# Written tables for the order inside each group, ScalarE's own steps and the output copies, with chunk banks that go round across batches

## The chip, the cores and the metric

The program runs on one core of a Trainium2 chip. The metric is device time in microseconds (us) of that core, from the first to the last instruction with what lies around it; a measurement is the median of several runs. Engines: TensorE (PE; PEld is its weight load), VectorE (DVE), ScalarE (ACT), GpSimd (POOL), and SyncE (SP), which issues most DMAs. PSUM has eight banks of 128 x 512 float32.

## The reference

One adaLN transformer layer on `x` of 4 x 1024 x 128, with 16 heads of 8 and a top-1 mixture of 8 experts:

```python
h = layernorm(x) * (1 + ca) + sa
Q, K, V = heads(h Wq^T + bq), heads(h Wk^T + bk), heads(h Wv^T + bv)
scores = Q K^T / sqrt(8) + lambda * (tanh(Q) J) tanh(K)^T        # causal
x = x + ga * (softmax(scores) V Wo^T + bo)
h = layernorm(x) * (1 + cb) + sb
e = argmax(h centroids^T); alpha = sigmoid(h . centroids[e])
y = h + relu(ln_e(h) W1e^T + b1e) W2e^T + b2e
x = x + gb * (alpha * y + (1 - alpha) * h)
```

`sa ... gb` come from a small conditioning vector of each batch.

## The kernel before

**Stages.** A start of some 80 us loads and prepares weights and batch 0. Then comes the attention, to about 601 us: 4 batches of 4 groups of 4 heads, so 16 groups, numbered 0 to 15 through all batches and 0 to 3 in each. Last come 46 tiles of 128 rows through the experts. The bodies of the attention are called `first` (batch 0), `middle` (batches 1 and 2) and `last` (batch 3). The batch's index is that of the attention; "batch 1's first group" is group 4.

**A group.** Q and K with their tanh terms are split in three bfloat16 parts each; a "stack" of 96 rows per head holds the products' terms, so that one matmul gives float32-like scores. A group has 12 units (a half of 512 queries by a block of 128 keys; the first half has units 0 to 3, the second 4 to 11) of 4 heads, that is 48 *slots*. At slot n TensorE makes score tile n (L1304, and L1308 for the causal corner) into one of three banks, ScalarE takes its exp (L1054) into the ring `PT` of four units, and TensorE later multiplies four exps of a unit with the values (`products`, L1273, float32, eight matmuls a unit, all into bank 7). When the units of a half are done, ScalarE copies bank 7 into `OT` (`evacuate`, L1035) and SP stores it in `o_raw`. Four banks are left for everything else.

**Chunks.** The softmax needs each row's maximum beforehand. It comes from 22 *chunks* `m0` to `m21` a group, made up to two groups ahead: TensorE computes a block of scores (L1233, L1238) into one or two of the four banks (`maximum`), VectorE reduces it (L1723 or L1730). Chunk 21 closes a group's maxima; item `T` turns them into a row of the stack (VectorE, L1708 to L1401), which SP stores (`send_maxima`) ahead of the group's slot 0. Chunk 0 is the one that waits until the stacks of its group have been loaded (`stack_in`, 12 DMAs of L409).

**Other items.** `P` items prepare the next batch in group 0: transposition X, projections Q, K, V and the term J, each in two halves. X, Q, K, J are taken out of their bank by ScalarE, V by VectorE (`projected`, four additions, L1401, into `VA`; V0 first waits until all four `load_values` of the batch at hand are in, `values_in`). `R` items belong to the batch before: O0 and O1 (output projection, L1181), H0 and H1 (transposition), S (expert scores), C (places). `D` items are steps of VectorE alone, such as `denominators`, `attended` (numerators times reciprocals, which SP loads), `stats_x0`, `best`, `place` and `stats_b`, the row statistics of batches 2 and 3.

**Who runs in which order.** Every engine runs its program in order and waits for semaphores. TensorE works the items of a slot behind the slot's score, and then the products due at that slot. VectorE takes the items in the same order and D items where they stand in the list. ScalarE takes, behind an exp, the P halves of that slot, then its own steps (`norm_rows`: normalised rows of the next batch; `tanh_q`, `first_q`, `tanh_k`, `first_tanh_k`, `first_k`, `first_j`: parts for GpSimd; `norm_x`, `norm_h`, `sigmoid` for the batch before), then the copies of bank 7. GpSimd splits the parts (`split`, three steps a tensor, in the order Q, tanh K, K, J), once runs `later_rows` (22 small steps, L735 to L749, on the statistics of batches 2 and 3), and makes the rows for the experts. The first row step of batch 2 waits for `later_rows`.

**SP's program** in `first`: store of the first half of group 0, maxima, parts of Q; the store of group 0's second half; in group 1 the other parts, both halves of group 1, and behind the store of the second half the loads of batch 1's groups 0 and 1 (12 stack loads and one of values each). In `middle`: in group 1 first the reciprocals for the batch before (`load_reciprocals`, which waits until GpSimd has split K, as it overwrites K), then as above.

**The order now.** The chunks of a group run in the order of their numbers: `SEQ` lists chunks 6 to 21 of the next group, chunks 0 and 1 of the one after, T, and chunks 2 to 5. `schedule` inserts P, R and D items at places given in 33rds of the list, and `PLACES` gives each item its slot. ScalarE's own steps are put by formulas (`act_steps`), the copies behind unit 5 (first half) and unit 1 of the next group (second half). `banks` deals out the four banks by turns, anew for each body, so that the first item on each bank in a batch waits until all earlier reductions are done (`freed`).

Of the kernel before, what the change touches and what calls it, by code (L numbers as in the profile page):

```python
# [46 lines left out]
def build(nc, x, Wq, bq, Wk, bk, Wv, bv, Wo, bo, J, lam, cent, gamma, beta, W1, b1, W2, b2, c, wmod, out):  # L47
    ctx = ExitStack()
    with ctx:
# [184 lines left out]
        POST_AT = {0: ((12, "D", "denominators"),),  # L234
                   1: ((14, "D", "attended"), (16, "R", "O0"), (17, "D", "stats_x0"), (18, "R", "O1"), (20, "D", "stats_x1")),
                   2: ((15, "R", "H0"), (16, "R", "H1"), (17, "D", "stats_h0"), (18, "D", "stats_h1"), (20, "R", "S")) +
                      tuple((22 + n, "D", ("best", n)) for n in range(6)) + ((28, "D", "weigh"),),
                   3: ((2, "R", "C"),) + tuple((4 + n, "D", ("place", n)) for n in range(3))}
        NORMS_AT = dict(middle=dict(x=(2, 0), h=(3, 0)), last=dict(x=(1, 2), h=(2, 0)))

        POST_LAST = {0: ((10, "D", "denominators"), (24, "D", "attended"), (26, "R", "O0"), (27, "D", "stats_x0"), (28, "R", "O1"),
                         (29, "D", "stats_x1")),
                     1: tuple((at + 1, kind, k) for at, kind, k in POST_AT[2]), 2: POST_AT[3] + ((9, "D", "pads"),), 3: ((0, "D", "table"),)}

        STATS_AT = {2: ((13, "D", ("stats_b", 2)),), 3: ((13, "D", ("stats_b", 3)),)}
# [1644 lines left out]
```

How the kernel before makes its waits and increments, by code:

```python
        @block.sync  # L422
# [1 line left out]
            sp.dma_start(X[:, 0:TB, :], x[0].rearrange("(t p) d -> p t d", p=P)).then_inc(x_in[0], 16)  # L424
            for n, w in enumerate((Wq, Wk, Wv, Wo)):
                sp.dma_start(wraw[:, n, :], w).then_inc(w_in, 16)
            sp.dma_start(wm[:, :], wmod).then_inc(w_in, 16)
            sp.dma_start(Jr[:, :], J.rearrange("h r c -> (h r) c")).then_inc(j_in, 16)
            for b in range(1, B):
                sp.dma_start(X[:, b * TB:(b + 1) * TB, :], x[b].rearrange("(t p) d -> p t d", p=P)).then_inc(x_in[b], 16)
            def ones(r):
                sp.dma_start(stacks[KROWS:MROWS, r, 1, :, :], onesb[0:(MROWS - KROWS) * 32, :]).then_inc(first_ones if r < 2 else ones_ok, 16)
            sp.wait_ge(consts_ok, 1)
            ones(0)
            ones(1)
            sp.dma_start(W1r.rearrange("p (e c) d -> p e (c d)", e=E), W1.rearrange("e (p c) d -> p e (c d)", c=FC)).then_inc(w1_in, 16)
# [15 lines left out]
            def send_maxima(g, index):  # L453
                sp.wait_ge(max_used, index + 1 + MB_)
                sp.dma_start(stacks[KROWS:MROWS, g, 0, :, :].rearrange("r h (t q) -> r (h t) q", t=TB), mrow[HG * TB:P, :]).then_inc(m_in, 16)
# [1 line left out]
            def store_half(b, g, half):  # L458
                sp.wait_ge(ot_ok, (b * NG + g) * 2 + half + 2)
                sp.dma_start(o_raw[bass.ds(b, 1), g, :, half * HALF:(half + 1) * HALF].rearrange("a p q -> (a p) q"),
                             OT[:, half, :]).then_inc(ot_out[half], 16)
```

## Time and profile before

| what | us |
|---|---|
| median of 3 runs (727.50 to 730.58) | 729.98 |
| the profiled execution | 726.89 |
| its span, first to last instruction | 725.1 |
| TensorE, VectorE, ScalarE, GpSimd busy | 652.2, 541.5, 497.1, 256.6 |

The profiled execution is 3.1 us under the median. Rows of a timeline give start, duration, engine, line, operation, tiles and count; matmuls overlap at their ends, so the busy time of one is longer than its distance to the next. A stretch is given in us from the span's start.

### The profile page before, as it was taken

The page shows a single profiled execution, that of the slowest core. Times are in us where ns is not written, and L with a number is a line of the kernel's source. Part 1 is how long each engine was busy: PE and PEld are TensorE (multiplying, and loading weights), DVE is VectorE, ACT ScalarE, POOL GpSimd, SP SyncE. Part 2 cuts the span into 40 slices and gives each one's busy share as a digit, 9 for nine tenths or more (in the row PEclk, how much of TensorE's full clock was granted, in tenths as well). Part 3 has the DMA queues.
Part 4 walks back from the last instruction along what each step waited for, and adds up shares of the span by engine and source line. Part 5 has one row for each costly group of instructions (what it writes and reads, how often), then busy time and mean ns, then how long its engine had stood idle before and what let it go on. Part 6 is the DMA issues. An engine that isn't in the chain of part 4 may idle for free.

```text
span 725.1 us, 15082 instructions
## 1 busy us (share of the span) xinstructions
PE 652.2 (90%) x5199; PEld 347.9 (48%) x5199; DVE 541.5 (75%) x1248; ACT 497.1 (69%) x1182; POOL 256.6 (35%) x340
## 2 busy tenths in 40 slices
PE   3658899999999989999999899998999999898793
PEld 2344335444444444444444444443544328887693
DVE  6969667988976789887667888868888703898452
ACT  1522388867889866777988487976677888657581
POOL 2004717500201753614139234220271302466643
PEclk9977699999999999999999999999999999999997
DMA  8466661415403250624405234516222656423400
GB/s 228 132 215 226 273 187 46 160 60 164 126 17 118 77 187 2 190 79 157 129 15 163 101 97 127 168 63 174 76 73 76 197 168 178 133 83 107 145 28 10
DMA packets 56211, 89.86 MB, mean 124 GB/s; under 512 B 11025, under 2 KB 26925, under 8 KB 55880
## 3 DMA queue, kind: packets, MB, share of 16 engines
q1 hardware_dynamic: 50484, 79.01, 34.9%
q0 software_dynamic: 3392, 7.90, 3.0%
q10 hardware_dynamic: 2260, 2.00, 0.9%
q8 instruction: 42, 0.69, 0.4%
q14 instruction: 33, 0.27, 0.1%
HBM read 50.07 MB, written 36.86 MB: 120 GB/s over the span
## 4 chain that ended last, share of the span: by engine, by line
PE 58%; DVE 13%; DMA 8%; POOL 7%; ACT 4%; issue 4%; SPq 4%; ACTq 1%; DVEq 0%; POOLq 0%
PE PS L1304 15%; PE PS L1273 14%; PE PS L1233 12%; PE PS L1366 3%; PE PS L1355 3%; DVE PS L1723 3%; PE PS L1308 3%; DMA arenaB<-r_den 3%; ACT arenaA L1054 2%; DMA q_parts<-arenaB 2%; DVE arenaB L1401 2%; PE PS L1170 2%; POOL arenaA L712 1%; SPq L409 1%; POOL arenaA L704 1%
## 5 line engine op out<-in xcount | busy, mean ns | idle before, releaser
L1054 ACT ACTIVATE arenaA<-PS 128x512 f32<-128x512 f32 (+3 forms) x768 | 329.9, 497 | 120.9 <-PE PS L1308 79.8
L1723 DVE CUSTOM_DVE_ANT_0 PS<-PS,mask 128x1024 f32<-128x1024 f32 (+3 forms) x256 | 260.6, 1037 | 74.0 <-PE PS L1233 71.9
L1304 PE MATMUL PS<-arenaA 99*128 99x512 bf16 (+3 forms) x768 | 215.6, 331 | 2.6 <-ACT arenaA L1054 1.0
L1233 PE MATMUL PS<-arenaA 96*128 96x512 bf16 (+3 forms) x768 | 194.9, 336 | 12.0 <-DVE block_max L1730 3.6
L1273 PE MATMUL PS<-arenaA,Vs 128*9 128x512 f32 (+3 forms) x1536 | 153.3, 490 | 1.1 <-ACT OT L1035 0.7
L1304 PEld LDWEIGHTS PS<-arenaA 99*128 99x128 bf16 x768 | 72.6, 98 | 165.3 <-ACT arenaA L1054 107.4
L1730 DVE TENSOR_REDUCE block_max<-PS 128x8 f32<-128x1024 f32 (+1 forms) x96 | 100.2, 1044 | 15.5 <-PE PS L1238 15.2
L1308 PE MATMUL PS<-after,identb 128*128 128x128 bf16 x512 | 104.7, 221 | 0.0
L1233 PEld LDWEIGHTS PS<-arenaA 96*128 96x128 bf16 x768 | 67.8, 100 | 71.2 <-DVE maxima L1723 20.5
L871 POOL DMA_INDIRECT out_dram<-arenaA x46 | 46.3, 1006 | 77.0 <-DVE arenaA L1401 73.6
L1104 ACT ACTIVATE arenaA<-PS,b1p 128x128 f32<-128x128 f32 x184 | 52.9, 373 | 25.5 <-PE PS L1355 25.5
L1355 PE MATMUL PS<-arenaA 128*128 128x128 f32 x368 | 50.3, 280 | 7.3 <-DVE arenaA L1846 6.1
L1273 PEld LDWEIGHTS PS<-arenaA,Vs 128*9 128x9 f32 x1536 | 28.5, 89 | 51.9 <-issue 26.1
L1308 PEld LDWEIGHTS PS<-after,identb 128*128 128x128 bf16 x512 | 50.5, 99 | 4.0 <-issue 0.7
L1238 PE MATMUL PS<-identb,after 128*128 128x128 bf16 x256 | 50.7, 226 | 0.0
L1366 PE MATMUL PS<-arenaA 128*128 x368 | 48.7, 276 | 1.6 <-issue 0.9
L1355 PEld LDWEIGHTS PS<-arenaA 128*128 128x128 f32 x368 | 44.6, 191 | 10.9 <-DVE arenaA L1846 10.7
L814 POOL DMA_INDIRECT by_expert<-arenaB,slot x24 | 23.5, 980 | 67.2 <-PE PS L1273 65.7
L1366 PEld LDWEIGHTS PS<-arenaA 128*128 128x128 f32 x368 | 44.7, 192 | 2.2 <-issue 2.1
L683 POOL TENSOR_TENSOR arenaB<-arenaB 128x1024 f32<-128x1024 f32 x12 | 25.6, 2136 | 51.3 <-ACT arenaB L913 45.3
L1723 DVE DVE_READ_ACCUMULATOR2_ANT maxima<- 128x1 f32 x256 | 35.6, 139 | 0.2
L1846 DVE COPY arenaA<-PS 128x128 f32<-128x128 f32 x46 | 12.9, 283 | 27.1 <-PE PS L1346 27.0
(220 smaller groups left out, 690.0 us busy)
## 6 DMA issues: line engine op xcount, KB each, us to landing
arenaA<-k_parts SPq DMA_DIRECT2D x96, 128.0 KB, 2.7
arenaA<-q_parts SPq DMA_DIRECT2D x93, 128.0 KB, 2.6
o_raw<-OT SPq DMA_DIRECT2D x32, 256.0 KB, 2.4
arenaA<-by_expert SPq DMA_DIRECT2D x31, 192.5 KB, 3.5
q_parts<-arenaB SPq DMA_DIRECT2D x18, 256.0 KB, 3.6
k_parts<-arenaB SPq DMA_DIRECT2D x18, 256.0 KB, 3.9
arenaA<-in_L_ffn_W_dram SPq DMA_DIRECT2D x2, 2048.0 KB, 11.4
w_turned<-arenaA SPq DMA_DIRECT2D x2, 2048.0 KB, 7.0
```

The source lines that it names most:

```text
L871: g.indirect_dma_start(out_rows, bass.IndirectOffsetOnAxis(ap=XSI[n % NX][:, TOKEN:GATE], axis=0), YS[:, n % U, :], None, bounds_check=B * ...
L1054: a.activation(PT[:, u % EB, h, off:HALF], PS[:, 4 + n % SB_, off:HALF], ACT.Exp).then_inc(exp_ok, 1)
L1104: last = a.activation(HR[:, n % 3, k * P:(k + 1) * P], PS[:, 3 + n % 2, k * P:(k + 1) * P], ACT.Relu, bias=b1p[:, bass.ds(expert[n] * FC + ...
L1233: last = mm(PS[:, place + c0 // HALF, at:at + c1 - c0], SQ(g, h)[0:KROWS, t * P:(t + 1) * P], SK(g, h)[0:KROWS, c0:c1], start=(at == 0), s ...
L1238: last = mm(diag, after[:, :], identb[:, :], start=False, stop=True, skip_group_check=True)
L1273: last = mm(PS[32 * h:32 * h + VW, 7, off:HALF], Vs[:, g, (kb * HG + h) * VW:(kb * HG + h + 1) * VW], PT[:, u % EB, h, off:HALF], start=(k ...
L1304: last = mm(bank[:, off:HALF], SK(g, h)[0:MROWS, kb * P:(kb + 1) * P], SQ(g, h)[0:MROWS, qc * HALF + off:(qc + 1) * HALF], start=True, sto ...
L1308: last = mm(bank[:, off:off + P], identb[:, :], after[:, :], start=False, stop=True, skip_group_check=True)
L1355: last = mm(PS[:, 3 + n % 2, k * P:(k + 1) * P], W1C[n % 3][:, k * P:(k + 1) * P], XT[:, n % 3, :], start=(k == 0), stop=True, skip_group_ ...
L1366: last = mm(PS[:, 6 + n % 2, 0:D], HR[:, n % 3, k * P:(k + 1) * P], W2T[:, bass.ds(expert[n] * FF + k * P, P)], start=(k == 0), stop=(k == ...
L1723: v.tensor_tensor_reduce(out=src, in0=src, in1=mask[:, S - n:S], scale=1.0, scalar=-3e38, op0=ALU.add, op1=ALU.max, accum_out=maxima[:, pl ...
L1730: v.tensor_reduce(block_max[:, place % 2, heads[0]:heads[-1] + 1, t, 0:t + 1], src.rearrange("p h (c q) -> p h c q", q=P), AX.X, ALU.max). ...
```

## The change

The order inside each group is now written out: `ORDER` has for each body and group a row of (slot, kind, groups ahead, item). Chunks come in any order as long as chunk 0 stands first for its group and chunk 21 last. `VALUES_AT` is a new table of the same kind as before (the slot behind which each unit's products run; 48 and more is the next group). `OUT_AT` gives the slots of the two copies of bank 7 (first half of the group at hand; second half of the one before), and `STEPS_AT` the place of each of ScalarE's own steps as 48 x group + slot. `SEQ`, `schedule`, `act_steps` and `LAG` go. `banks` deals out banks through all four batches in one sequence. SP's and GpSimd's programs, the start and the expert tiles are untouched.

The table before, for comparison, has in `first` group 0 V0 at 32; in group 2 `stats_b` 2 behind 17, chunk 0 of group 4 at 33; in group 3 `stats_b` 3 behind 18. In `middle` group 0 it has X at 17 and 20, Q at 23 and 27, K at 29 and 32, V at 35 and 36, J at 39 and 41, T at 41; `first_tanh_k` behind 41, `first_k` behind 43; in group 1 `attended` behind 21, O0 at 27, O1 at 31; H at 18 and 22 of group 2; row steps at 1, 3, 5 and so on to 15.

```diff
-        BODIES = dict(first=schedule("first", True, STATS_AT, False), middle=schedule("middle", True, POST_AT, False), last=schedule("last", False, POST_LAST, True))
...
+        ORDER = dict(
             first=(
+                ((0, "m", 1, 7), (0, "m", 1, 9), (3, "m", 1, 12), (6, "m", 1, 11), (7, "m", 1, 10), (10, "m", 1, 6), (12, "P", 0, 0),
+                 (14, "P", 0, 1), (15, "m", 1, 8), (17, "P", 0, 2), (18, "P", 0, 3), (19, "m", 1, 14), (20, "P", 0, 4), (20, "P", 0, 5),
+                 (21, "m", 1, 17), (21, "P", 0, 6), (23, "P", 0, 7), (25, "m", 1, 16), (27, "m", 1, 20), (28, "m", 1, 18), (29, "m", 2, 0),
...
+                ((0, "m", 1, 15), (1, "m", 1, 17), (4, "m", 1, 9), (5, "m", 1, 20), (7, "m", 2, 0), (8, "m", 1, 6), (10, "m", 1, 8), (13, "m", 1, 7),
+                 (16, "m", 1, 19), (18, "m", 1, 13), (20, "m", 1, 16), (22, "m", 1, 11), (23, "m", 1, 14), (26, "m", 1, 18), (28, "m", 1, 12),
+                 (29, "m", 1, 10), (32, "m", 1, 21), (36, "D", 0, ("stats_b", 2)), (36, "m", 2, 3), (37, "T", 1, 0), (38, "m", 2, 2),
+                 (39, "m", 2, 4), (42, "m", 2, 1), (45, "m", 2, 5),),
...
+                 (34, "m", 1, 18), (36, "m", 1, 13), (38, "m", 1, 21), (39, "m", 2, 1), (40, "T", 1, 0), (42, "m", 2, 2), (42, "m", 2, 4),
+                 (42, "D", 0, ("stats_b", 3)), (46, "m", 2, 5), (47, "m", 2, 3),)),
             middle=(
+                ((2, "m", 1, 6), (4, "m", 1, 7), (5, "m", 1, 9), (8, "m", 1, 11), (11, "m", 1, 10), (12, "m", 1, 12), (16, "m", 1, 8),
+                 (17, "P", 0, 0), (17, "P", 0, 1), (18, "m", 1, 13), (21, "m", 1, 14), (21, "D", 0, "denominators"), (21, "m", 1, 15),
+                 (25, "P", 0, 2), (25, "P", 0, 3), (25, "m", 1, 19), (28, "m", 1, 16), (29, "m", 1, 18), (29, "P", 0, 4), (29, "P", 0, 5),
...
+                ((1, "m", 1, 11), (5, "m", 1, 8), (7, "m", 1, 7), (9, "m", 1, 17), (12, "m", 1, 12), (13, "m", 1, 15), (16, "m", 1, 13),
+                 (18, "m", 1, 6), (18, "D", 0, "attended"), (21, "m", 1, 16), (22, "R", 0, "O0"), (23, "D", 0, "stats_x0"), (25, "R", 0, "O1"),
...
+            middle=((8, 14, 14, 18, 22, 28, 35, 43, 43, 45, 51, 51),
+                       (12, 19, 19, 19, 30, 31, 38, 43, 43, 44, 44, 53),
...
+        OUT_AT = dict(first=((17, 9), (22, 4), (23, 4), (25, 8)), middle=((19, 5), (22, 9), (22, 9), (28, 5)), last=((15, 0), (26, 12), (19, 6), (26, 4)))
+        STEPS_AT = dict(
+            first=((0, "rows", 0), (0, "rows", 1), (4, "rows", 2), (5, "rows", 3), (5, "rows", 4), (7, "rows", 5), (9, "rows", 6), (9, "rows", 7),
+                 (24, "tanh_q", 0), (25, "first_q", 0), (43, "tanh_k", 0), (46, "first_tanh_k", 0), (47, "first_k", 0), (47, "first_j", 0),),
+            middle=((0, "rows", 0), (8, "rows", 1), (8, "rows", 2), (11, "rows", 3), (11, "rows", 4), (12, "rows", 5), (14, "rows", 6), (14, "rows", 7),
+                 (26, "tanh_q", 0), (26, "first_q", 0), (32, "tanh_k", 0), (32, "first_tanh_k", 0), (42, "first_k", 0), (44, "first_j", 0),
+                 (88, "norm_x0", 0), (89, "norm_x1", 0), (129, "norm_h0", 0), (131, "norm_h1", 0), (138, "sigmoid", 0),),
...
+        def numbered(body):
             groups, n = [], 0
+            for g, row in enumerate(ORDER[body]):
                 items = []
+                for at, kind, ahead, k in row:
+                    items.append((n, at, kind, (g + ahead) % NG, ahead, k))
                     n += kind != "D"
                 groups.append(items)
             return groups, n
+        BODIES = {body: numbered(body) for body in ORDER}
+        BODY_OF = ("first",) + ("middle",) * (B - 2) + ("last",)
...
-        BANKS = {body: banks([(it[2], it[5]) for items in groups for it in items if it[2] != "D"])
-                 for body, (groups, _) in BODIES.items()}
+        every = [((b, it[0]), it[2], it[5]) for b in range(B) for items in BODIES[BODY_OF[b]][0] for it in items if it[2] != "D"]
+        BANKS = dict(zip([it[0] for it in every], banks(every)))
...
+        def freed(b, i):
+            before = BANKS[b, i][1]
+            by_act = lambda m: BY_ACT[BODY_OF[m[0]]][m[1]]
+            dve_was = [m for m in before if m is not None and not by_act(m)]
+            act_was = [m for m in before if m is not None and by_act(m)]
+            dve_value = max(dve_use(BODY_OF[m[0]], *m) for m in dve_was) + 1 + MB_ if dve_was else dve_use("first", 0, 0) + MB_ if None in before else None
+            act_value = max(act_use(BODY_OF[m[0]], *m) for m in act_was) + 1 if act_was else None
             return dve_value, act_value
...
-                            for at, step, ahead in steps.get((g, u), ()):
-                                if at == h:
-                                    step(b + ahead)
-                        if u == LAG + 3:
-                            evacuate(b, g, 0)
-                        if u == LAG - 1 and b * NG + g:
-                            before = b * NG + g - 1
-                            evacuate(before // NG, before % NG, 1)
+                            for at, name, t in STEPS_AT[body]:
+                                if at == g * NU * HG + n:
+                                    step, ahead = STEPS[name]
+                                    step(b + ahead, *((t,) if name == "rows" else ()))
+                            if n == OUT_AT[body][g][0]:
+                                evacuate(b, g, 0)
+                            if n == OUT_AT[body][g][1] and b * NG + g:
+                                before = b * NG + g - 1
+                                evacuate(before // NG, before % NG, 1)
```

## Rows read from the trace of the kernel before

**Rows 1.** The page: busy us of each engine, share of span, instructions.

```profile
PE 652.2 (90%) x5199; PEld 347.9 (48%) x5199; DVE 541.5 (75%) x1248; ACT 497.1 (69%) x1182; POOL 256.6 (35%) x340
```

**Rows 2.** Stretches of batches 1, 2 and 3: length, busy us, PEclk, DMA share, GB/s.

```profile
208.50:344.20 135.70, 131.09 (x1089) 60.18 (x1088) 108.62 (x217) 105.10 (x241) 54.79 (x71) 1.00 0.35 110
344.20:480.70 136.50, 132.31 (x1087) 61.31 (x1086) 108.22 (x216) 105.22 (x242) 54.86 (x72) 0.99 0.35 111
480.70:601.00 120.30, 114.56 (x980) 48.50 (x978) 81.47 (x175) 91.43 (x221) 28.17 (x59) 1.00 0.38 119
```

**Rows 3.** Waits of TensorE from 82 to 601 us: total, times, longest.

```profile
PE PS L1181 <- DVE maxima L1723: 5.8, 2, 2.9
...
PE PS L1233 <- DVE block_max L1730: 1.1, 2, 0.7
```

**Rows 4.** Timeline of SP in group 2: start, us, engine, line, operation.

```profile
157.61 0.32 SPq L460 DMA_DIRECT2D o_raw<-OT  x1
157.99 3.80 SPq L409 DMA_DIRECT2D arenaA<-q_parts  x6
161.83 4.88 SPq L409 DMA_DIRECT2D arenaA<-k_parts  x6
```

**Rows 5.** Two tiles' DMAs: `k_parts` from 148 to 182, then `Vs` from 100.

```profile
DMA to landing us min/median/max: 2.5/2.7/3.9
...
DMA to landing us min/median/max: 2.6/2.6/2.6
```

**Rows 6.** Timeline of ScalarE in group 2, the copy of bank 7.

```profile
156.88 0.66 ACT L1035 ACTIVATE OT<-PS 128x512 f32<-128x512 f32 x1
```

**Rows 7.** Timelines of SP, TensorE, VectorE and ScalarE in group 0.

```profile
104.64 0.59 SPq L450 DMA_DIRECT2D Vs<-arenaB  x1
...
102.39 1.02 PE L1170 MATMUL PS<-HT,wT 128*128 128x512 f32 x2
...
110.73 0.89 DVE L1401 TENSOR_TENSOR arenaB<-PS,bv_b 128x128 f32<-128x128 f32 x4 [0.32 <-PE PS L1162]
...
98.49 2.07 ACT L1054 ACTIVATE arenaA<-PS 128x512 f32<-128x512 f32 x4 [0.18 <-PE PS L1304]
```

**Rows 8.** Timelines of VectorE, GpSimd (first, last of 22) and ScalarE, groups 3 and 4.

```profile
191.61 1.64 DVE L1436 BATCH_NORM_STATS2 stat<-X 128x6 f32<-128x128 f32 x8
...
193.34 0.23 POOL L735 TENSOR_TENSOR lnt<-stat 128x16 f32<-128x16 f32 x1 [55.47 <-DVE stat L1436]
...
199.45 0.22 POOL L749 TENSOR_TENSOR lnt<-lnt 128x16 f32<-128x16 f32 x1
...
205.16 1.00 ACT L1054 ACTIVATE arenaA<-PS 128x256 f32<-128x256 f32 x3 [0.68 <-PE PS L1308]
...
210.01 0.49 ACT L943 ACTIVATE arenaB<-X,lnt 128x128 f32<-128x128 f32 x1
...
212.08 0.87 ACT L1054 ACTIVATE arenaA<-PS 128x384 f32<-128x384 f32 x2
```

**Rows 9.** Timeline of TensorE in group 2: one product unit, then two together.

```profile
166.20 1.05 PE L1273 MATMUL PS<-arenaA,Vs 128*9 128x512 f32 x8
...
168.69 1.90 PE L1273 MATMUL PS<-arenaA,Vs 128*9 128x512 f32 x16
```

**Rows 10.** Stretches with their granted clock (third number from the end).

```profile
82.00:120.00 38.00, 37.48 (x234) 15.84 (x233) 23.69 (x46) 31.15 (x63) 14.06 (x12) 0.89 0.42 135
...
266.00:269.40 3.40, 3.11 (x22) 2.34 (x23) 3.19 (x10) 1.70 (x4) 0.00 (x0) 1.00 0.91 305
...
401.30:404.70 3.40, 3.28 (x12) 2.42 (x13) 2.27 (x7) 0.60 (x1) 0.00 (x0) 0.50 0.84 271
```

**Rows 11.** Timelines of GpSimd, SP and VectorE ahead of O0 in batch 1.

```profile
245.35 2.14 POOL L683 TENSOR_TENSOR arenaB<-arenaB 128x1024 f32<-128x1024 f32 x1 [3.01 <-ACT arenaB L920]
...
258.02 0.58 SPq L536 DMA_DIRECT2D arenaB<-r_den  x1
...
262.69 2.61 DVE L1401 TENSOR_TENSOR arenaB<-arenaB 128x1024 f32<-128x1024 f32 x1 [1.73 <-DMA arenaB<-r_den]
```

More of the change, by code:

```diff
@@ L213, in build @@
         EARLY = 6
-        STEPS = 33
         per_bank = lambda t: max(1, HALF // ((t + 1) * P))
@@ L233, in build @@
         MOMENTS, POOL_MOMENTS = 5 + 3 * NEWTON, 6 + 4 * NEWTON
[L234 to L245, printed above, removed]
@@ L247, in build @@
-        SIGMOID_IN = dict(middle=(2, 9), last=(1, 9))
-        PLACES = dict(
-            first=(
[4 rows of a table removed]
-            middle=(
[4 rows of a table removed]
-            last=(
[3 rows of a table removed]
-                ()))
-        VALUES_AT = dict(
-            first=(
[4 rows of a table removed]
-            middle=(
[4 rows of a table removed]
-            last=(
[4 rows of a table removed]
-        def schedule(body, prep, post, last):
-            groups, n = [], 0
-            for g in range(NG):
-                seq = list(SEQ)
-                extra = [(at, "P", k) for k, at in enumerate(PREP_AT)] if g == 0 and prep else []
-                extra += post.get(g, ())
-                for at, kind, k in reversed(sorted(extra, key=lambda it: it[0])):
-                    seq.insert(min(len(seq), at * len(SEQ) // STEPS), (kind, 0, k))
-                seq = [it for it in seq if not last or g + it[1] < NG]
-                places, slots = list(PLACES[body][g]), []
-                for kind, _, k in seq:
-                    slots.append(places.pop(0) if kind != "D" else slots[-1] if slots else 0)
-                assert not places and slots == sorted(slots)
+        ORDER = dict(
+            first=(
[17 rows of a table added]
+            middle=(
[20 rows of a table added]
+            last=(
[16 rows of a table added]
@@ L298, in schedule @@
+        def numbered(body):
+            groups, n = [], 0
+            for g, row in enumerate(ORDER[body]):
+                assert [it[0] for it in row] == sorted(it[0] for it in row)
                 items = []
-                for m, (kind, ahead, k) in enumerate(seq):
-                    items.append((n, slots[m], kind, (g + ahead) % NG, ahead, k))
+                for at, kind, ahead, k in row:
+                    items.append((n, at, kind, (g + ahead) % NG, ahead, k))
                     n += kind != "D"
@@ L985, in norm_h1 @@
                 post_norm(b, row_tile, h_tile, 4, h_moments).then_inc(pay_ok, 1)
-            def act_steps(body):
-                steps = {}
-                if body != "last":
-                    for t in range(TB):
-                        steps.setdefault((0, t // 2), []).append((1 + 2 * (t % 2), lambda b, t=t: norm_rows(b, t), 1))
-                    for k, which in ((3, (tanh_q, first_q)), (5, (tanh_k, first_tanh_k, first_k)), (9, (first_j,))):
-                        for n, step in enumerate(which):
-                            assert unit_of(body, 0, "P", k) + (n + 1) // 2 < NU
-                            steps.setdefault((0, unit_of(body, 0, "P", k) + (n + 1) // 2), []).append((1 if n % 2 else 3, step, 1))
-                if body != "first":
-                    steps.setdefault(SIGMOID_IN[body], []).append((3, sigmoid, -1))
-                    for name, which in (("x", (norm_x0, norm_x1)), ("h", (norm_h0, norm_h1))):
-                        g, u = NORMS_AT[body][name]
-                        for n, step in enumerate(which):
-                            steps.setdefault((g, u + n), []).append((1 + n, step, -1))
-                return steps
+            STEPS = dict(rows=(norm_rows, 1), tanh_q=(tanh_q, 1), first_q=(first_q, 1), tanh_k=(tanh_k, 1), first_tanh_k=(first_tanh_k, 1),
+                         first_k=(first_k, 1), first_j=(first_j, 1), norm_x0=(norm_x0, -1), norm_x1=(norm_x1, -1), norm_h0=(norm_h0, -1),
+                         norm_h1=(norm_h1, -1), sigmoid=(sigmoid, -1))
             def middle0(n):
@@ L1283, in _ @@
             for gi in range(B * NG):
-                body = "first" if gi < NG else "middle" if gi < (B - 1) * NG else "last"
                 for u in range(NU):
-                    due.setdefault(gi * NU * HG + VALUES_AT[body][gi % NG][u], []).append((gi // NG, gi % NG, u))
+                    due.setdefault(gi * NU * HG + VALUES_AT[BODY_OF[gi // NG]][gi % NG][u], []).append((gi // NG, gi % NG, u))
             def attention(b, body):
```

26 lines of the change are left out of this document (8 added, 18 removed), and 70 rows, old and new, of tables (first, last, middle).

## The prediction

> **What bounds the kernel now.** The first view is the table of stretches, one per batch of the attention: busy time of each engine in each [rows 2]. TensorE is the engine to watch. The page has it busy for 652.2 us, 90% of the span [rows 1], and in batches 1, 2 and 3 it stands idle for 135.70 - 131.09 = 4.6, 136.50 - 132.31 = 4.2 and 120.30 - 114.56 = 5.7 us, together 14.5 us. VectorE is busy for 80, 79 and 68% of them, ScalarE for 77, 77 and 76%. So an order that is better for TensorE can give back 14.5 us of idle time at most, and what it saves in the spacing of the matmuls themselves. The second view is TensorE's waits in the same 519 us [rows 3]: the two waits ahead of the output projection O0 (L1181, 2.9 us each, one in batch 1 and one in batch 2) are the largest entry, waits on the reductions of chunks at a batch's start are 1.1 us. Then the question for every item that moves forward is whether what it waits for from a queue moves forward too. The queues' code is untouched. For that I read the timelines of SP, VectorE, GpSimd and ScalarE round three places of the first batch [rows 4 to 8].
>
> **What the change costs, place by place.** Most items only trade places inside a group and do the same matmuls, reductions and activations. Three moved items meet a wait that was hidden until now.
>
> (1) Chunk 0 of batch 1's first group. It is the item that waits for that group's twelve stack loads (`stack_in`). In the first batch it moves from slot 33 to slot 7 of group 2. SP issues these loads behind the store of group 1's second half (157.61, then 157.99 to 161.79 and 161.83 to 166.71) [rows 4], and the store waits for ScalarE's copy of that half, which ran at 156.88 behind slot 7's exp [rows 6]. The new table puts the copy behind slot 4, about 1.0 us earlier (two exps of its size take 0.87 [rows 8]). The last load starts 0.6 before 166.7 and needs 2.7 to land [rows 5]: 168.8 before, 167.8 after. TensorE is at slot 7 at about 156.7 (it runs a little ahead of the copy at 156.88). It waits 167.8 - 156.7 = 11.1 us; if the second six loads are issued in 3.8 as the first six are, 10.0. I take 10.5 (9.5 to 11.5). Everything is behind TensorE here: scores, hence exps, hence products. DMA, VectorE and ScalarE gain nothing by the pause, so it is paid in full.
>
> (2) The values' half V0 of batch 1 moves from slot 32 to slot 21 of the first group. Its step on VectorE first waits until all four value loads of batch 0 are in (`values_in`); the last is issued at 104.64 [rows 7] and lands 2.6 later [rows 5], at 107.2. Slot 21 was at about 98.5 (ScalarE's exps 20 to 23 begin at 98.49). Ahead of it now stand four more projection halves at 1.02 each, so V0 is due on VectorE at about 103 and blocks it for 4.2 us. Behind it in the queue are V1 and chunk 16. TensorE goes on for about 3.0 us (six scores, V1, chunk 16), to chunk 20 at slot 27, whose banks are those of V0 and V1. They are free at 107.2 + 2 x 0.89 = 109.0, against 105.9: a wait of 3.1 us (1.0 to 4.2).
>
> (3) The row statistics of batch 3 (`stats_b` 3) move from behind slot 18 to behind slot 42 of group 3, and the normalisation of batch 2's first rows on ScalarE from slot 1 to slot 0 of group 4. In between lies GpSimd's `later_rows`, 22 small steps from 193.34 to 199.67, 6.3 us, started by the statistics' 1.64 us [rows 8]; until now this ended 10 us ahead of its use. Slot 42 is at about 206.0 (exps 40 to 42 begin at 205.16); its two chunks are reduced by about 208.3 (estimate, 0.9 each behind the matmuls); then 1.64 and 6.3 give 216.2, one row step and one exp 217.2. Slot 4 of group 4, which needs the exp behind that row step, was reached at about 212 (exps 4 and 5 begin at 212.08). The wait is 5.2 us (4 to 6).
>
> (4) The clock. After the 2.9 us wait that ends at 401.3 the granted clock is 0.50 for 3.4 us, which costs half of that, 1.7; after its twin, which ends at 266, it stays at 1.00 [rows 10]. When TensorE came back at 82, the first 38 us had a mean of 0.89, that is 8.4 us at half and 4.2 lost. So for the three waits above between 0 and 11 us; I take 2.5 behind (1), 0.8 behind (2) and 1.7 behind (3), together 5.0. The Trainium skill (TensorE: Matmul & The Clock Gate, Part 1) states that the low clock is the default and only sustained activity releases it, so that every long idle gap is paid for a second time. The wait that ended at 266 does not bear this out at 2.9 us, the one at 401.3 does; by the rule no wait of this size is free and the sum would be at least 0.9 higher, by the milder row 5.0 lower.
>
> Sum of the costs: 10.5 + 3.1 + 5.2 + 5.0 = 23.8 us (15 to 32).
>
> **What it gives.** (5) O0's wait. The reciprocals' load goes out at 258.02, when GpSimd has split K, and VectorE has it at 262.69 [rows 11]. GpSimd stood idle until 245.35 for ScalarE's `first_tanh_k`, at slot 41, and K's split came after that one's. Now `first_tanh_k` is at slot 32 and `first_k` at 42, so K's split starts where the other one started, about 6 us earlier; the load goes behind the store at slot 9 of group 1 (about 253.5) and lands at about 258.2. `attended` comes behind slot 18, and three products (1 us each) at slot 19 cover it. So 2 x 2.9 = 5.8 goes, and the half clock behind one of them, 1.7: 7.5 (4 to 7.5).
>
> (6) Banks go round from batch to batch: the first items of a batch no longer wait for all reductions of the last one, 1.1 us [rows 3] (0 to 1.1).
>
> (7) Runs of products. One product unit alone takes 1.05, two in a row 1.90 [rows 9]: 0.2 saved whenever two share a slot. The tables of products have 152 different slots before (36 + 2 x 38 + 40) and 136 after (31 + 2 x 33 + 39): 16 x 0.2 = 3.2. Nine pairs of float32 projection or transposition halves come together in one slot too; no row shows that saving alone, so 0 to 9 x 0.2, and I take 1.8 as it is the same change of operand type on the same engine: 5.0 (3.2 to 5.0).
>
> (8) The other 14.5 - 5.8 - 1.1 = 7.6 us of idle time: some goes, some is made anew by ScalarE's normalisations between exps, 0.49 a row tile [rows 8] and eight of them at slots 40 and 41 of a group. I take 2.0 less (-3 to 5).
>
> Sum of the gains: 7.5 + 1.1 + 5.0 + 2.0 = 15.6 us (4 to 19). The bank order alone adds no instruction, and the tail behind 601 us keeps its order; so neither adds to the sum. What hides the later routing steps of batch 2 (slot places at slot 22 of group 14 instead of 6, pad rows at 29 instead of 9) is that their users stand behind slot 37's column turn on SP and behind group 14's ninth product unit on GpSimd, due at slot 42 (44 before); without that cover the 20 slots would cost about 10 us.
>
> Net 23.8 - 15.6 = +8.2 us on the profiled 726.9: 735.1. The median of the runs is 730.0, 3.1 above that one, so 738.2 for a median: **738**.
>
> **Rivals.**
> A, faster: TensorE's idle time in batches 1 to 3 is filled almost whole, gains 19, while the three waits of the first batch cost their lower bounds and no clock, 15: -4 or better, 726 or less. It decides where the gains pass the costs by 3.65 us. For it: 14.5 us of idle is there to take. Against it: wait (1) alone has 9.5 as its floor.
> B, no change: gains near 18 and costs near 20: 728 to 733. For it: the bounds overlap widely.
> C, slower by more: the half clock lasts behind each of the waits as it did behind 82 us (4.2 each, 12.6 instead of 5.0), 746; or batches 1 to 3 get new waits behind the normalisations (the -3 of (8)), 743, both 751. The page of the skill named above speaks for the first; the row at 266 against it.
> D, the loads move with their user: SP would have to issue them before the store of group 1's half. That would leave (1) and its clock out, 13.0 less: 725. SP's program order excludes it.
>
> **How the numbers follow.** Forecast (734 to 745) 0.58, C (745 up) 0.12, B 0.20, A 0.10. Half a percent, 3.65 us, is what a measurement of this kernel can tell from no change. Faster 0.10, same 0.20, slower 0.70. The range leaves out about 1 in 10 at either side: 726 to 750; the likeliest case alone 734 to 745.
>
> **What would show it.** TensorE idle about 10 us in group 2 of the first batch, ended by loads of `k_parts`; 4 to 5 us at the start of batch 1 with ScalarE's first row step waiting for GpSimd's small steps; VectorE idle until the last `Vs` load lands in group 0. O0's waits gone and the reciprocals' load some 4 us earlier in its batch. Batches 1 to 3 some 3 to 7 us shorter each, the first batch about 20 longer with the start of batch 1 counted to it. Wrong would make it: the loads landing before slot 7 is reached, or idle time in batches 1 to 3 that grows.

## The result and the profile after

The new kernel takes 731.88 us (median of 20 runs, 729.57 to 735.30), the kernel before in the same series 728.67 (20 runs). The ratio is 1.0044 with a 95% interval of 1.0028 to 1.0060: slower by 3.2 us, where +8.2 was forecast. The profiled execution's span is 729.4, against 725.1.

The costs came where and about as large as forecast; the gains were larger. The stretches of the four batches of the new kernel come first (length, then busy us of TensorE, its weight load, VectorE, ScalarE and GpSimd, then granted clock, DMA share and GB/s):

```profile
82.70:226.80 144.10, 128.48 (x1007) 57.49 (x1006) 99.02 (x194) 98.12 (x221) 30.66 (x19) 0.92 0.33 106
226.80:363.10 136.30, 130.28 (x1095) 62.35 (x1094) 107.17 (x217) 104.34 (x239) 59.78 (x93) 0.97 0.35 111
363.10:491.30 128.20, 127.97 (x1087) 61.10 (x1085) 105.98 (x215) 104.38 (x241) 54.89 (x71) 1.00 0.37 118
491.30:604.70 113.40, 112.27 (x957) 48.52 (x954) 80.11 (x177) 91.06 (x219) 27.88 (x58) 1.00 0.39 125
```

Before, cut at the first score of each batch as here (208.6, 343.9, 480.4; the stretches of [rows 2] to within about 1 us), the four took 126.8, 135.3, 136.5 and 119.5. So batch 0 lost 17.3, batch 1 lost 1.0 (the cost of (3) falls into it), and batches 2 and 3 gained 8.3 and 6.1. TensorE's waits in the four batches answer to [rows 3]:

```profile
PE PS L1231 <- DMA arenaA<-k_parts: 9.9, 1, 9.9
PE PS L1301 <- ACT arenaA L1051: 5.0, 1, 5.0
PE PS L1231 <- DVE arenaB L1398: 4.7, 1, 4.7
PE PS L1231 <- DVE block_max L1726: 1.2, 2, 0.8
PE PS L1179 <- DVE arenaB L1398: 1.0, 1, 1.0
```

The first three are the forecast's (1), (3) and (2); the two waits ahead of O0 are down from 5.8 to 1.0.

**The stack loads (1).** SP and TensorE in group 2 of batch 0, beside [rows 4]:

```profile
162.54 0.32 SPq L471 DMA_DIRECT2D o_raw<-OT  x1
162.91 3.81 SPq L420 DMA_DIRECT2D arenaA<-q_parts  x6
166.76 3.78 SPq L420 DMA_DIRECT2D arenaA<-k_parts  x6
...
162.45 0.33 PE L1301 MATMUL PS<-arenaA 99*128 99x384 bf16 x1
162.62 0.22 PE L1305 MATMUL PS<-after,identb 128*128 128x128 bf16 x1
172.71 0.69 PE L1231 MATMUL PS<-arenaA 96*128 96x512 bf16 x2 [9.88 <-DMA arenaA<-k_parts]
```

The loads still follow the store of the group before, and chunk 0, 26 slots earlier in its group, now runs into them. TensorE stops at 162.8 and starts at 172.71.

**The values (2).** The last value load lands 2.3 behind its issue, VectorE idles for it, then takes V0 and V1 out of their banks, and TensorE waits for these banks (SP, VectorE, TensorE, beside [rows 7]):

```profile
105.76 0.60 SPq L461 DMA_DIRECT2D Vs<-arenaB  x1
...
108.16 1.68 DVE L1398 TENSOR_TENSOR arenaB<-PS,bv_b 128x128 f32<-128x128 f32 x8 [5.28 <-DMA Vs<-arenaB]
...
109.89 0.93 PE L1231 MATMUL PS<-arenaA 96*128 96x512 bf16 x2 [4.69 <-DVE arenaB L1398]
```

**The row statistics (3).** VectorE's statistics, the first and last of GpSimd's 22 steps, ScalarE's first row step and TensorE's slot 4, beside [rows 8]:

```profile
225.57 1.64 DVE L1433 BATCH_NORM_STATS2 stat<-X 128x6 f32<-128x128 f32 x8
...
227.29 0.23 POOL L746 TENSOR_TENSOR lnt<-stat 128x16 f32<-128x16 f32 x1 [80.03 <-DVE stat L1433]
...
233.41 0.22 POOL L760 TENSOR_TENSOR lnt<-lnt 128x16 f32<-128x16 f32 x1
...
233.76 0.49 ACT L954 ACTIVATE arenaB<-X,lnt 128x128 f32<-128x128 f32 x1 [5.91 <-POOLq L776]
...
234.79 0.50 PE L1301 MATMUL PS<-arenaA 99*128 99x384 bf16 x1 [4.96 <-ACT arenaA L1051]
```

**The clock (4).** Each of the three waits is followed by half clock, where [rows 10] had one wait of two without (the second number is the length, 0.50 the granted clock, so 1.2 GHz):

```profile
108.80:115.60 6.80, 5.71 (x22) 1.07 (x23) 3.38 (x10) 0.60 (x1) 4.54 (x3) 0.50 0.01 2
166.80:177.00 10.20, 4.29 (x21) 0.96 (x22) 0.89 (x2) 0.03 (x1) 0.00 (x0) 0.50 0.66 208
231.70:238.50 6.80, 3.71 (x17) 2.20 (x18) 1.99 (x3) 3.92 (x9) 1.44 (x7) 0.50 0.00 0
```

TensorE was back at 109.89, 172.71 and 234.79, so 5.7, 4.3 and 3.7 us of the spells fall on work, half of it lost: 6.9 us, where 5.0 stood.

### The profile page after: what moved, and what is told of

The parts are those of the page before. It is cut to its first block, busy times and chain, and to the rows that moved or that the text cites. A ratio compares the mean times of both kernels' runs of the same rounds, so it can differ in the third digit from the quotient of the medians.

```text
span 729.4 us, 15067 instructions
## 1 busy us (share of the span) xinstructions
PE 646.6 (89%) x5199; PEld 350.6 (48%) x5199; DVE 535.7 (73%) x1248; ACT 496.2 (68%) x1182; POOL 256.4 (35%) x340
## 4 chain that ended last, share of the span: by engine, by line
PE 70%; DVE 10%; DMA 6%; SPq 3%; ACT 3%; issue 3%; POOL 2%; ACTq 1%; DVEq 0%; POOLq 0%
PE PS L1271 18%; PE PS L1301 17%; PE PS L1231 16%; PE PS L1305 4%; PE PS L1352 4%; PE PS L1363 3%; SPq L420 3%; DVE PS L1719 2%; PE PS L1236 2%; DVE arenaB L1398 2%; ACT arenaA L1051 2%; DMA arenaB<-r_den 1%; DVE arenaA L1398 1%; PE PS L1179 1%; DMA w_turned<-arenaA 1%
## 5 line engine op out<-in xcount | busy, mean ns | idle before, releaser
L1719 DVE CUSTOM_DVE_ANT_0 PS<-PS,mask 128x640 f32<-128x640 f32 (+3 forms) x256 | 260.2, 1039 | 76.3 <-PE PS L1231 73.7
L1231 PE MATMUL PS<-arenaA 96*128 96x512 bf16 (+3 forms) x768 | 197.7, 338 | 24.4 <-DMA arenaA<-k_parts 9.9
L1726 DVE TENSOR_REDUCE block_max<-PS 128x8 f32<-128x1024 f32 (+2 forms) x96 | 99.5, 1044 | 25.3 <-PE PS L1236 24.4
L1271 PEld LDWEIGHTS PS<-arenaA,Vs 128*9 128x9 f32 x1536 | 30.4, 90 | 58.9 <-issue 32.2
L1089 ACT ACTIVATE arenaA<-arenaA 128x512 f32 x46 | 29.7, 647 | 4.5 <-PE PS L1352 3.8
```

Source lines behind the costliest of these rows:

```text
L1231: last = mm(PS[:, place + c0 // HALF, at:at + c1 - c0], SQ(g, h)[0:KROWS, t * P:(t + 1) * P], SK(g, h)[0:KROWS, c0:c1], start=(at == 0), s ...
L1271: last = mm(PS[32 * h:32 * h + VW, 7, off:HALF], Vs[:, g, (kb * HG + h) * VW:(kb * HG + h + 1) * VW], PT[:, u % EB, h, off:HALF], start=(k ...
L1719: v.tensor_tensor_reduce(out=src, in0=src, in1=mask[:, S - n:S], scale=1.0, scalar=-3e38, op0=ALU.add, op1=ALU.max, accum_out=maxima[:, pl ...
L1726: v.tensor_reduce(block_max[:, place % 2, heads[0]:heads[-1] + 1, t, 0:t + 1], src.rearrange("p h (c q) -> p h c q", q=P), AX.X, ALU.max). ...
```

## The experiments

Times of an experiment are compared as ratios to runs of the kernel before on the same chip (median 727 to 728); "the new kernel" is at 1.0044. Group lengths are taken from one group's first score to the next one's in the profile.

**Chunk 0 late.** Chunk 0 of batch 1's first group goes back to slot 33.

```diff
-(5, "m", 1, 20), (7, "m", 2, 0), (8, "m", 1, 6)
+(5, "m", 1, 20), (8, "m", 1, 6)
...
-(32, "m", 1, 21), (36, "D", 0, ("stats_b", 2))
+(32, "m", 1, 21), (33, "m", 2, 0), (36, "D", 0, ("stats_b", 2))
```

> The changed kernel with one item moved: in the first batch's group 2, chunk 0 of batch 1's first group stands at slot 33 again, behind chunk 21, instead of slot 7. Theory (three waits with the half clock behind each are the cost): the wait of 9.9 us and the half clock behind it (4.3 us at half after the restart, 2.1 lost) go, so about 12 us less than the changed kernel's 731.9: 720, a ratio to the kernel before of 0.988. Rival (the pause also lets VectorE, ScalarE and the queues catch up, and part of it comes back as other waits): 5 us less or little more, 727, ratio 0.997.

Measured: 719.66 us, ratio 0.9878 (0.9853 to 0.9902), 12.1 us below the new kernel; group 2 takes 27.5 instead of 39.3, 11.8 less. The wait and its clock are (1), with 13.0 forecast.

**Values late.** V0 and V1 of group 0 go behind slot 31.

```diff
-(21, "P", 0, 6), (23, "P", 0, 7), (25, "m", 1, 16), (27, "m", 1, 20), (28, "m", 1, 18), (29, "m", 2, 0),
+(25, "m", 1, 16), (27, "m", 1, 20), (28, "m", 1, 18), (29, "m", 2, 0), (31, "P", 0, 6), (31, "P", 0, 7),
```

> The changed kernel with two items moved: in the first batch's group 0, V0 and V1 stand at slot 31 instead of 21 and 23, behind the landing of the four value loads. Theory: the wait of 4.7 us and the half clock behind it (about 6 us at half, 3.0 lost) go: 7.7 less, 724, ratio 0.994. Rival (group 0 is bound by the half clock it starts with and by VectorE's queue, so that the wait moves to the next item): 2 us less, 730, ratio 1.002.

Measured: 726.83 us, ratio 0.9976 (0.9950 to 1.0002), 5.0 below the new kernel, between the theory and the rival. Group 0 takes 41.5 instead of 47.6, 6.1 less and not 7.7: part of the wait comes back, as 0.9 us on an exp (L1302) that the new kernel doesn't have there. The expert tiles took 3.5 more in this profile, of which below.

**Statistics early.** `stats_b` 3 goes behind slot 20.

```diff
-(20, "m", 1, 8)
+(20, "m", 1, 8), (20, "D", 0, ("stats_b", 3))
...
-(42, "D", 0, ("stats_b", 3)), (46, "m", 2, 5)
+(46, "m", 2, 5)
```

> The changed kernel with one step moved: in the first batch's group 3, the row statistics of batch 3 stand behind slot 20 instead of 42. Theory: ScalarE's wait for GpSimd's 22 small steps at slot 0 of batch 1 goes, 5.0 us and 1.9 of half clock: 6.9 less, 725, ratio 0.995. Rival (the wait is for something else that comes at the same time, such as the rows' other conditions): no change, 732, ratio 1.004.

Measured: 726.04 us, ratio 0.9974 (0.9955 to 0.9994), 5.1 below the new kernel. Group 4 takes 37.5 instead of 44.3: 6.8 less, (3) and its clock as this run's theory had them (6.9; the forecast had 5.2 + 1.7). But the repair has a price of its own: group 3 takes 29.8 instead of 28.7, as the statistics' 1.64 us now stand ahead of reductions for whose banks TensorE waits 0.9 us. In the profiled execution the expert tiles took 5 us more, too; at 730.56 it is the slowest of the ten.

**All three.** The three edits together leave the gains alone.

> The three moves together. Theory: costs add up, 12 + 7.7 + 6.9 = 26.6 less than 731.9: 705, ratio 0.968; then the gains of the change were about 23 us and not the 15.6 of the prediction. Rival (the gains were 15.6, and the three waits together cost only 18.8 as one hides part of the next or the start is what differs): 713, ratio 0.979.

Measured: 708.01 us, ratio 0.9722 (0.9697 to 0.9748). The theory (0.968) and the rival (0.979) both lie outside the interval. The repairs together give (1.0044 - 0.9722) x 728 = 23.4 us, against the forecast's sum of 23.8 for the costs; by groups it is 6.2, 11.8 and 6.8 less in groups 0, 2 and 4 and 1.1 more in group 3. What is left is a gain of 20.2 us, where the sum had 15.6 and its upper bound 19. The stretches of batches 1, 2, 3 and of group 12 alone in this version:

```profile
208.70:338.20 129.50, 128.39 (x1094) 61.39 (x1093) 106.28 (x214) 104.13 (x240) 55.04 (x71) 1.00 0.37 117
338.20:466.70 128.50, 128.03 (x1088) 61.16 (x1086) 105.93 (x215) 104.38 (x241) 54.95 (x71) 1.00 0.37 118
466.70:580.10 113.40, 112.26 (x961) 48.50 (x962) 80.05 (x177) 91.09 (x219) 27.95 (x58) 1.00 0.39 125
466.70:497.60 30.90, 30.78 (x268) 14.69 (x266) 28.00 (x56) 22.03 (x52) 0.00 (x0) 1.00 0.39 113
```

Group 12 in the kernel before, as a stretch:

```profile
480.40:515.50 35.10, 32.54 (x276) 14.61 (x274) 28.34 (x57) 21.88 (x51) 1.63 (x7) 1.00 0.38 108
```

And TensorE's waits in that stretch of the kernel before (in this version no wait is listed for group 12):

```profile
PE PS L1233 <- DVE maxima L1723: 1.5, 3, 0.6
PE PS L1181 <- DVE arenaB L1401: 0.8, 1, 0.8
```

The batches are shorter by 5.8, 8.0 and 6.1. TensorE's idle time in them falls from 14.5 [rows 2] to 1.1 + 0.5 + 1.1 = 2.7 us, and its busy time falls as well, by 8.1. Batch 3 has no O0 wait of 2.9 us and one merge of products; 4.2 of its 6.1 us come in group 12. That is the open point for the runs that follow.

**The bank ring alone.** All tables as before; the dealing of banks stays new.

```diff
-        OUT_AT = dict(first=((17, 9), (22, 4), (23, 4), (25, 8)), middle=((19, 5), (22, 9), (22, 9), (28, 5)), last=((15, 0), (26, 12), (19, 6), (26, 4)))
+        OUT_AT = dict(first=((23, 7),) * 4, middle=((23, 7),) * 4, last=((23, 7),) * 4)
```

(`ORDER`, `VALUES_AT` and `STEPS_AT` likewise.)

> All tables as before; only the dealing of the four banks goes round through all batches in one sequence. Theory, term (6): the 1.1 us of waits on reductions at a batch's start go, 726.7 beside the kernel before at 727.8, ratio 0.998 to 0.999. Rival: the bank order gives nothing, or the changed sequence makes other first items wait, 1.000 or above.

Measured: 725.15 us, ratio 0.9959 (0.9932 to 0.9985). The 1.1 us on `block_max` [rows 3] are gone from the list of waits, and groups 4 and 8, the first of their batches, are 0.6 and 0.5 shorter. The forecast's 1.1 is at the edge of the interval. Of the rest this profile shows 2.6 us in group 0, where the granted clock had a mean of 0.97 instead of 0.90; that comes from the start, not from the ring. It also shows group 5 longer by 2.5 us and group 9 shorter by 1.5: O0's waits are 2.8 and 2.9 us, as before, but half clock follows the first for 6.8 us and the second not at all, where the kernel before had none and 3.4. So a wait of this size was paid differently in the two traces, and whether the ring gives more than 1.1 stays open.

**New table for batch 3 alone.**

```diff
             first=((5, 9, 16, 16, 27, 27, 29, 43, 46, 47, 47, 47),
...
+            first=((6, 11, 15, 17, 25, 26, 36, 40, 40, 45, 47, 47),
...
-            middle=((8, 14, 14, 18, 22, 28, 35, 43, 43, 45, 51, 51),
+            middle=((11, 16, 22, 22, 24, 31, 35, 40, 41, 46, 46, 51),
...
-last=((15, 0), (26, 12), (19, 6), (26, 4))
+last=((15, 7), (26, 12), (19, 6), (26, 4))
```

(The other tables of these two bodies likewise.)

> New tables in the body of batch 3 alone (groups 12 to 15), except that the copy of the second half in group 12 stays behind slot 7; the bodies of batches 0 to 2 have the tables before. Theory: batch 3's own order is what term (8) sized too low; its 6.1 us come from that table alone, plus 1.1 for the bank ring: 720.6, ratio 0.990. Rival: batch 3 gained because batch 2 hands its work over in a better state (TensorE less behind at slot 0 of group 12), so that the table alone gives 2.0 as (8) had it: 725, ratio 0.996.

Measured: 721.67 us, ratio 0.9893 (0.9838 to 0.9947). The total meets the theory, the profile splits it: batch 3 takes 115.6, 3.9 less than before, and group 12 takes 33.1, half way between 35.1 and 30.9. So about two thirds of batch 3's gain are its own table. For the other 2.2 us the groups before it must be in the new order too (the copy at slot 0, which this run has at 7, was not tried apart). In group 12 the trace shows what they are: a wait ahead of O0 that the new kernel doesn't have,

```profile
PE PS L1180 <- DVE arenaB L1399: 1.0, 1, 1.0
```

and one more unit of products, eight matmuls of 0.83 us together as recorded, which batch 2's old table hands over to group 12.

**New table for batches 1 and 2 alone.**

```diff
-            first=((5, 9, 16, 16, 27, 27, 29, 43, 46, 47, 47, 47),
+            first=((6, 11, 15, 17, 25, 26, 36, 40, 40, 45, 47, 47),
...
-            last=((11, 15, 15, 15, 22, 25, 31, 34, 37, 44, 51, 54),
+            last=((13, 19, 19, 22, 24, 35, 35, 43, 43, 45, 50, 55),
```

(The other tables of these two bodies likewise.)

> New tables in the body of batches 1 and 2 alone. Theory: the gains add up by batch, 5.9 + 8.0 = 13.9 us in the two batches, with no wait in batch 0 and none on the row statistics: 713.9, ratio 0.981. Rival: part of that gain depends on the new order in the groups on either side, and half of it goes: 721, ratio 0.990.

Measured: 713.33 us, ratio 0.9782 (0.9729 to 0.9836), 14.8 us less than before: the theory. Batches 1 and 2 take 130.0 and 128.7, batch 3 its 119.5 of before. Group 12, with the old table behind the new order, still takes 35.1 and has the waits on VectorE's reductions of the kernel before (1.5 us in three).

**New tables for batches 1 to 3.** As the last, with `last` new too.

> New tables in batches 1, 2 and 3, the table before in batch 0. Theory: the sum of the gains of the batches, 5.9 + 8.0 + 6.1 = 20.0 us: 707.8, ratio 0.9725, the same as with the new first table without its three waits (0.9722), as batch 0's own new order is worth nothing (its length there was 127.1 beside 126.7). Rival: the first table's new order matters for batch 1's start and the ratio is 0.977 or more.

Measured: 707.01 us, ratio 0.9705 (0.9651 to 0.9759): the theory. This is the fastest median of all kernels here, not told apart from the version with the three repairs. Batch 0 gains nothing by its new order, so the three waits bought nothing: its groups 1 to 3 take 84.3 us here, with the order before, and 85.7 in the version with the three repairs.

**Group 12 with its chunks where they were.** The version with the three repairs; only the slots of group 12's 16 chunks of the next group are those of the table before (eleven of them shown).

```diff
-(16, "m", 1, 7), (18, "m", 1, 14), (20, "m", 1, 13), (22, "m", 1, 20), (23, "m", 1, 11), (25, "m", 1, 17), (26, "m", 1, 19), (27, "m", 1, 16), (30, "m", 1, 10), (32, "m", 1, 18), (33, "m", 1, 21)
+(21, "m", 1, 7), (24, "m", 1, 14), (24, "m", 1, 13), (26, "m", 1, 20), (26, "m", 1, 11), (28, "m", 1, 17), (30, "m", 1, 19), (30, "m", 1, 16), (33, "m", 1, 10), (34, "m", 1, 18), (35, "m", 1, 21)
```

> The version without the three waits (0.9722), with one thing put back: the 16 chunks of the next group that group 12 works stand at the slots that the table before had (two each behind slots 24, 26 and 30), in the new sequence. Theory: group 12's 4.2 us come from spreading its chunks, as VectorE's reductions no longer hold the four banks when TensorE wants them; put back, group 12 takes 34 to 35 us instead of 30.9 with waits on the reductions at slots 28 to 35, and the total is 711, ratio 0.977. Rival: the gain comes from the shared slots of products and of O0 and from ScalarE's steps; group 12 stays at 31 and the total at 708, 0.972.

Measured: 711.81 us, ratio 0.9792 (0.9734 to 0.9850). Group 12 takes 34.8 us again, the other groups are within 0.1 of the version with the three repairs. The stretch of group 12:

```profile
466.30:501.10 34.80, 32.20 (x268) 14.36 (x266) 28.14 (x56) 22.20 (x52) 0.00 (x0) 1.00 0.35 101
```

TensorE's waits in it, on VectorE's reductions:

```profile
PE PS L1220 <- DVE maxima L1732: 1.3, 1, 1.3
PE PS L1232 <- DVE maxima L1720: 1.0, 2, 0.5
```

Theory: put back, the old places of group 12's chunks cost 3.9 us. But 1.3 of the waits stand ahead of item T (L1220), which in the new table is at 37, two slots behind the chunk 21 that was put back to 35 (39 before); so the run puts back the size, not every wait at its old place. In the kernel before, the waits on chunks in this group are the 1.5 us of idle time shown above.

The trace has the same 268 matmuls as in the version with the repairs, with 2.5 us more idle time and 1.4 us more *busy* time (32.20 against 30.78): a third of what this waiting costs is booked as busy. One of the waits shows how:

```profile
484.10 0.60 PE L1302 MATMUL PS<-arenaA 99*128 99x512 bf16 x2
485.13 0.55 PE L1232 MATMUL PS<-arenaA 96*128 96x512 bf16 x2 [0.43 <-DVE maxima L1720]
```

Where nothing waits, such scores start 0.22 us apart, so the chunk could have started at 484.54. It starts 0.59 later; 0.43 of that is booked as idle, and 0.16 lies under the end of the last score's record.

**Products apart.** The version with the three repairs, with shared slots of products in batches 1 to 3 drawn apart (`middle`, group 2, shown; the copy of the first half in group 12 moves from slot 15 to 17, two copies of a second half by one).

```diff
-(11, 11, 11, 22, 29, 35, 35, 37, 44, 51, 51, 51)
+(11, 12, 13, 22, 29, 35, 36, 37, 44, 51, 52, 53)
```

> The version without the three waits (0.9722), with product units that share a slot in batches 1 to 3 moved to slots of their own, one or two later: 30 separations in batches 1 and 2 and 9 in batch 3, 39 in all. Theory, term (7): each costs 0.21 us of spacing, 8.2 in all: 716, ratio 0.983. Rival: the spacing is hidden where TensorE waits for exps anyhow, so a third of it or less shows: 710.5 or less, ratio 0.976 or less.

Measured: 717.04 us, ratio 0.9874 (0.9815 to 0.9933). Batches 1, 2 and 3 are longer by 2.4, 2.6 and 3.2, together 8.2, which is 39 x 0.21. By ratio it is 11 us, with some 5 either way. That the sum meets 39 x 0.21 so well is in part luck: over the batches (15, 15 and 9 separations) it is 0.16, 0.17 and 0.36 each. In batch 1 O0's wait shrinks from 1.0 to 0.4 beside it, and batch 3 has two new waits of 0.8 us together. With these taken out it is 0.2, 0.2 and 0.3.

**K's parts late.** The version with the three repairs, with four of ScalarE's steps as before.

```diff
-(32, "tanh_k", 0), (32, "first_tanh_k", 0), (42, "first_k", 0), (44, "first_j", 0)
+(39, "tanh_k", 0), (41, "first_tanh_k", 0), (43, "first_k", 0), (47, "first_j", 0)
```

> The version without the three waits (0.9722), with ScalarE's tanh_k, first_tanh_k, first_k and first_j of batches 1 and 2 behind slots 39, 41, 43 and 47 as before (32, 32, 42 and 44 in the new table). Theory, term (5): GpSimd splits K about 6 us later, the reciprocals come later by as much, and O0, now five slots earlier than before, waits 5 to 7 us in each of the two batches, with half clock behind it: 10 to 16 us, 718 to 724, ratio 0.986 to 0.994. Rival: the order of the items, not ScalarE's steps, took O0's waits away: 708 to 711.

Measured: 722.11 us, ratio 0.9921 (0.9895 to 0.9947), 14.1 us more than the version with the three repairs. TensorE's waits over batches 1 to 3:

```profile
PE PS L1180 <- DVE arenaB L1399: 8.7, 2, 4.4
```

Half clock of 6.8 us goes with the one wait and of 3.4 with the other; 5.9 and 3.3 of it fall on work, 4.6 lost; 8.7 + 4.6 = 13.3, and groups 5 and 9 are longer by 6.3 and 5.9. The theory holds in the total: ScalarE's steps for K, by way of GpSimd and the reciprocals, set when O0 can run. The single waits are shorter than the 5 to 7 us it had.

## Why the forecast was wrong in size

The sign was right, and so were the three large places where time was lost. The net came out at 3.2 us instead of 8.2 and lies where the rival of no change had its band (728 to 733), though not with that rival's sums: it had gains of 18 and costs of 20, measured are 20.2 and 23.4.

- **(1), (2), (3):** waits of 9.9, 4.7 and 5.0 us against 10.5, 3.1 and 5.2. (2) lies above its upper bound of 4.2: the last value load was issued at 105.76 instead of 104.64, and TensorE came to the chunk at 105.20 instead of 105.9. Releasers, queues and slots were as described.
- **(4), clock:** 6.9 against 5.0. Waits and clock together are 26.5. The repairs gave 23.4, as group 0 got back 6.2 of its 7.6 and the third repair costs 1.1 itself. That this meets the forecast's 23.8 is in part luck.
- **(5), O0's waits:** the mechanism holds, as shown by putting four steps back. The reciprocals' load went out 5.9 us behind group 5's first score (277.04 - 271.1), against 258.02 - 248.3 = 9.7 before [rows 11], so about 4 us earlier as forecast. In the version with the repairs waits of 1.0 and 0.2 are left, so (5) gave 4.6 and the half clock of 1.7: 6.3 against 7.5.
- **(6), bank ring:** its waits went; 1.1 is at the edge of what was measured.
- **(7), runs of products:** for units of products the price of about 0.21 us holds; the 11 merges in batches 1 to 3 give 2.3 us, below the term's lower bound of 3.2 (the other five are in batch 0, which gained nothing). The float32 pairs, for which 1.8 stood, gave some 0.4. Two halves of a projection (Q) in the kernel before and, behind three scores, the pair in the version with the repairs:

```profile
358.80 1.02 PE L1170 MATMUL PS<-HT,wT 128*128 128x512 f32 x2
359.66 0.38 PE L1304 MATMUL PS<-arenaA 99*128 99x512 bf16 x1
...
362.02 1.02 PE L1170 MATMUL PS<-HT,wT 128*128 128x512 f32 x2
362.88 0.60 PE L1233 MATMUL PS<-arenaA 96*128 96x512 bf16 x2
```

```profile
352.96 0.82 PE L1302 MATMUL PS<-arenaA 99*128 99x512 bf16 x3
353.62 1.88 PE L1169 MATMUL PS<-HT,wT 128*128 128x512 f32 x4
355.34 0.49 PE L1232 MATMUL PS<-arenaA 96*128 96x512 bf16 x2
```

A half takes 0.86 us from its start to the next matmul's, and the pair 1.72: nothing saved. The scores ahead start 0.22 apart, and so does the pair behind the last of them. K's halves in this batch take 1.04 and 0.91 before and 1.72 as a pair, 0.2 less; the transposition H takes 0.44 for each half before and 0.93 as a pair. So it is about 0.2 in each of batches 1 and 2, and the forecast's reason, the same change of operand type as with products, doesn't hold for these pairs.

- **(8), the rest of the idle time, is the step that failed.** It was a lump of 2.0 us (-3 to 5). Batches 1 to 3 gained 19.9 us; (5) has 6.3 of it, (6) 1.1 and (7) 2.7, and 9.8 are left, nearly twice the upper bound. Batch 3, which has neither (5) nor (6) and one merge of (7), gained 6.1 (0.8 of it is the unit of products that is now done ahead of group 12). The view of [rows 3] has, between the two lines shown there, waits that the sum never priced one by one:

```profile
PE PS L1233 <- DVE mrow L1401: 1.8, 3, 1.4
PE PS L1233 <- DVE maxima L1723: 1.5, 3, 0.6
```

The longest of the first line is in group 13, all three of the second are in group 12. There the table before has chunks in pairs at 24, 26 and 30 with a single one between; VectorE needs about 1.0 us for each and TensorE finds no free bank. The new table spaces them at one to three slots. [rows 9] and the other rows gave the price of two units in one slot; no row was read for two chunks behind one slot. These places explain 1.5 us by the idle time in the kernel before, and 3.9 by putting them back into the new order. For the rest of the 9.8 no place was put back by a run.
- **The ceiling failed with it.** "14.5 us of idle time at most" was read as the most that waits can give back, beside the spacing of runs. Over batches 1 to 3, idle time fell by 11.8 us and busy time by 8.1. Merges of products explain 2.3 of the latter, half clock 1.7 and the float32 pairs 0.4. The other 3.7 us are busy time that nothing in the sum stood for. In group 12 the removal of 2.5 us of idle time gave 3.9 us. At 0.16 us under the record ahead of each wait, and with 20 waits listed in these batches before and 3 in the version with the repairs, 2.7 of the 3.7 would be hidden waiting (an estimate); the rest stays open. The Trainium skill (Perfetto Trace Analysis, Identifying the Most-Contended Engine) warns that matmul busy time is no good measure of how close TensorE is to its limit, because matmuls are pipelined. The trace agrees: 30.78 and 32.20 us for the same 268 matmuls.

So the sum had sharp prices for three new waits and none for the many small ones that the same table removed.

## What to carry to other kernels

When a reordering is judged, price what it removes with the same care as what it adds: walk the old order slot by slot in one group of each kind and look where two users of one bank pool stand together. TensorE's idle time was no ceiling on the gain here, as the start of each wait lies under the record ahead of it (0.59 us of delay, 0.43 booked as idle); compare start-to-start distances of the same work. And an item that moves forward needs all its inputs to move too: here three items whose inputs stayed (12 stack loads, four value loads, one statistic) cost 23.4 us for an order that, in its batch, was worth nothing, and putting the three back, or that batch's tables, gave 708.0 and 707.0 us.
